# Splitting a bias into bf16 parts on three partitions instead of through DRAM, with a new order of the first stage

### What is the reference?

```python
def L0_ffn(x):                       # per unit of 256 tokens
    n1 = layernorm(x, w, b)
    rw = gating(n1, smha_sim, smha_gates)
    q, k, v = (einsum('btc,ech,bte->bth', n1, w_, rw) for w_ in (q_proj, k_proj, v_proj))
    attn = softmax(causal(q @ k.T * scale)) @ v
    hs = x + einsum('bth,ehc,bte->btc', attn, o_proj, rw)
    n2 = layernorm(hs, w2, b2)
    rw2 = gating(n2, moe_sim, moe_gates)
    return hs + einsum(gelu(n2 @ w1[e]), w2, rw2)
# then L1_cond (one expert per unit, silu) and L1_ffn's router: the end of stage A
...
def L2_ffn(x):
    logits = (einsum('tzd,ed->tze', x, phi_w) + phi_b).reshape(t, z, 64, 32)   # phi_b: 2048 values
    D, C = softmax(logits, axis=3), softmax(logits, axis=2)
    ...
# L3_cond: w_bot[b] = sum over g of y[b, g] * weight[g] * mask, then x @ w_bot[b] + bias
```

### Which lines change?

In the kernel before, phi_b lies as 128 x 16 in SBUF. GpSimd splits it there, stores the parts to a DRAM scratch and loads them back, once into phib3 on three partitions and once into selPx. In the kernel after, phi_b is loaded three times over, on partitions 0 to 2, 2,048 columns each. Steps PHA (cast), PHB (times a column of 0 or 1) and PHC (subtract) run on half the columns at a time, once per half and level of the split, and leave in each partition its own part. At the end of stage A one cast fills phib3, and selPx is filled from phib3 directly. TensorE's first LG waits for GpSimd's phib_ready in place of the DMA. The lists of stage A are changed on PE, ACT, DVE and POOL; those of stage B stay. The diff has the beginning of each list, POOL's in full, and all else in full.

```diff
@@ ORDER_A: the orders of stage A @@
     "PE": """
-    COND.0 NT0.0 LOG0.0 GTR0.0 COND.1 SPR0.0 NT0.1 QK.0 LOG0.1 SC.0 VT.0 PT.0 GTR0.1 AT.0 SPR0.1 COND.2 O1.0
-    QK.1 VT.1 SC.1 NT1.0 NT0.2 LOG1.0 MH0.0 PT.1 MH1.0 LOG0.2 AT.1 GTR1.0 SPR1.0 O1.1 MOE.0 GTR0.2 NT1.1 UG0.0
-    SPR0.2 LOG1.1 COND.3 UG1.0 MH0.1 MH1.1 DN.0 NT0.3 QK.2 L1G.0 LOG0.3 SC.2 GTR1.1 VT.2 SPR1.1 PT.2 GTR0.3 AT.2
-    COND.4 MOE.1 SPR0.3 UG0.1 O1.2 UG1.1 QK.3 DN.1 NT1.2 SC.3 L1G.1 NT0.4 LOG1.2 VT.3 PT.3 MH0.2 GTR1.2 MH1.2
-    AT.3 LOG0.4 SPR1.2 O1.3 MOE.2 GTR0.4 NT1.3 UG0.2 SPR0.4 LOG1.3 COND.5 UG1.2 MH0.3 MH1.3 DN.2 NT0.5 QK.4
-    L1G.2 GTR1.3 LOG0.5 SPR1.3 VT.4 SC.4 MOE.3 PT.4 GTR0.5 UG0.3 AT.4 SPR0.5 COND.6 O1.4 UG1.3 QK.5 DN.3 NT1.4
...
+    COND.0 NT0.0 LOG0.0 GTR0.0 SPR0.0 COND.1 QK.0 NT0.1 VT.0 LOG0.1 SC.0 PT.0 AT.0 GTR0.1 SPR0.1 COND.2 O1.0
+    QK.1 NT1.0 VT.1 SC.1 LOG1.0 NT0.2 MH0.0 PT.1 MH1.0 LOG0.2 AT.1 GTR1.0 SPR1.0 O1.1 MOE.0 GTR0.2 NT1.1 UG0.0
+    SPR0.2 LOG1.1 COND.3 UG1.0 MH0.1 DN.0 MH1.1 QK.2 L1G.0 GTR1.1 NT0.3 SC.2 SPR1.1 LOG0.3 VT.2 PT.2 MOE.1 AT.2
+    GTR0.3 UG0.1 COND.4 SPR0.3 O1.2 UG1.1 NT0.4 QK.3 LOG0.4 DN.1 NT1.2 SC.3 L1G.1 LOG1.2 VT.3 PT.3 GTR0.4 MH0.2
+    AT.3 MH1.2 GTR1.2 COND.5 SPR1.2 O1.3 MOE.2 SPR0.4 NT1.3 UG0.2 LOG1.3 NT0.5 UG1.2 MH0.3 LOG0.5 QK.4 DN.2
+    GTR1.3 MH1.3 L1G.2 GTR0.5 SC.4 VT.4 SPR1.3 PT.4 COND.6 AT.4 MOE.3 SPR0.5 UG0.3 O1.4 UG1.3 QK.5 DN.3 NT1.4
...
     "ACT": """
-    AF0.0 GX0.0 GTR0.0 RW0.0 RW1.0 AF0.1 QKC.0 EX.0 GX0.1 VC.0 PTC.0 GTR0.1 RW0.1 RW1.1 QKC.1 VC.1 AF1.0 AF0.2
-    EX.1 GU0.0 PTC.1 GX1.0 GU1.0 GTR1.0 GX0.2 GTR0.2 AF1.1 SI0.0 RW0.2 RW1.2 SI1.0 GU0.1 GU1.1 AF0.3 GX1.1 DN.0
-    QKC.2 LX.0 GTR1.1 EX.2 VC.2 GX0.3 PTC.2 GTR0.3 RW0.3 SI0.1 RW1.3 SI1.1 QKC.3 DN.1 AF1.2 AF0.4 LX.1 EX.3
...
+    AF0.0 GX0.0 GTR0.0 RW0.0 RW1.0 QKC.0 AF0.1 VC.0 EX.0 GX0.1 PTC.0 GTR0.1 RW0.1 RW1.1 QKC.1 AF1.0 VC.1 EX.1
+    AF0.2 PTC.1 GU0.0 GX1.0 GU1.0 GTR1.0 GX0.2 GTR0.2 AF1.1 SI0.0 RW0.2 RW1.2 SI1.0 GU0.1 DN.0 GU1.1 GX1.1 QKC.2
+    GTR1.1 AF0.3 LX.0 EX.2 VC.2 PTC.2 GX0.3 GTR0.3 SI0.1 RW0.3 RW1.3 SI1.1 AF0.4 QKC.3 DN.1 AF1.2 GX0.4 LX.1
...
     "DVE": """
-    LN0.0 NH0.0 GA0.0 GB0.0 GE0.0 LN0.1 S8A0.0 NH0.1 S8A1.0 GA0.1 MXA.0 GB0.1 GE0.1 S8B0.0 S8B1.0 S8A0.1 LN0.2
+    LN0.0 NH0.0 GA0.0 GB0.0 GE0.0 LN0.1 S8A0.0 S8A1.0 NH0.1 GA0.1 MXA.0 GB0.1 GE0.1 S8B0.0 S8B1.0 LN0.2 S8A0.1
     S8A1.1 LN1.0 NH0.2 NH1.0 MXA.1 GA1.0 GB1.0 GA0.2 S8B0.1 GE1.0 S8B1.1 GB0.2 S8M0.0 S8M1.0 GE0.2 LN1.1 NH1.1
-    X1.0 HM0.0 GA1.1 LN0.3 S8A0.2 HM1.0 S8A1.2 NH0.3 GB1.1 GE1.1 LA.0 L1.0 GA0.3 MXA.2 GB0.3 GE0.3 S8M0.1 S8M1.1
-    S8B0.2 S8B1.2 X1.1 LN0.4 S8A0.3 NH0.4 HM0.1 S8A1.3 LN1.2 HM1.1 NH1.2 MXA.3 LA.1 GA1.2 GB1.2 L1.1 GE1.2
-    S8B0.3 S8B1.3 S8M0.2 GA0.4 S8M1.2 GB0.4 LN1.3 GE0.4 NH1.3 X1.2 HM0.2 GA1.3 LN0.5 S8A0.4 HM1.2 S8A1.4 NH0.5
...
+    X1.0 HM0.0 GA1.1 LN0.3 S8A0.2 HM1.0 S8A1.2 GB1.1 NH0.3 GE1.1 LA.0 MXA.2 L1.0 GA0.3 S8M0.1 S8M1.1 GB0.3 GE0.3
+    X1.1 S8B0.2 S8B1.2 LN0.4 HM0.1 S8A0.3 NH0.4 S8A1.3 LN1.2 HM1.1 NH1.2 GA0.4 GB0.4 LA.1 MXA.3 GE0.4 GA1.2 L1.1
+    GB1.2 GE1.2 S8B0.3 S8B1.3 S8M0.2 S8M1.2 LN1.3 NH1.3 X1.2 LN0.5 S8A0.4 NH0.5 GA1.3 HM0.2 GB1.3 S8A1.4 HM1.2
+    GE1.3 GA0.5 GB0.5 GE0.5 LA.2 MXA.4 L1.2 S8M0.3 S8M1.3 S8B0.4 S8B1.4 X1.3 LN0.6 S8A0.5 NH0.6 HM0.3 S8A1.5
...
     "POOL": """
-    RA0.0 RG0.0 RA0.1 RG0.1 PH.0 W.0 WA.0 W.1 WA.1 RA0.2 W.2 RA1.0 WA.2 W.3 WA.3 W.4 WA.4 RG1.0 W.5 WA.5 RG0.2
-    W.6 PX.0 WA.6 RA1.1 W.7 WA.7 RG1.1 RA0.3 RG0.3 RA0.4 RA1.2 RG1.2 RG0.4 RA1.3 RG1.3 RA0.5 RG0.5 RA0.6 RA1.4
-    RG1.4 RG0.6 RA1.5 RG1.5 RA0.7 RG0.7 RA1.6 RG1.6 RA1.7 RG1.7""",
+    RA0.0 RG0.0 RA0.1 RG0.1 PHA.0 PHB.0 PHC.0 PHA.1 PHB.1 RA0.2 PHC.1 RA1.0 PHA.2 PHB.2 PHC.2 PHA.3 PHB.3 RG1.0
+    PHC.3 W.0 RG0.2 WA.0 PX.0 W.1 RA1.1 WA.1 W.2 WA.2 RA0.3 RG1.1 W.3 WA.3 W.4 WA.4 W.5 WA.5 W.6 RG0.3 WA.6 W.7
+    WA.7 RA0.4 RA1.2 RG0.4 RG1.2 RA1.3 RA0.5 RG1.3 RG0.5 RA0.6 RA1.4 RG1.4 RG0.6 RA1.5 RA0.7 RG1.5 RG0.7 RA1.6
+    RG1.6 RA1.7 RG1.7""",
@@ -323,8 +324,6 @@
         self.mask_ready = sem("mask_ready")
         self.b_loaded = sem("b_loaded")
         self.phib_ready = sem("phib_ready")
-        self.parts_stored = sem("parts_stored")
-        self.parts_loaded = sem("parts_loaded")
         self.yr_ready = sem("yr_ready")
         self.yn_ready = sem("yn_ready")
         self.zn_stats = sem("zn_stats")
@@ -554,9 +553,9 @@
         varz = [tb([P, K]) for _ in range(U)]
         uT = [tb([P, K, P]) for _ in range(U)]
 
-        phib = sb("phib", [P, 16])[:, :]
-        phib_parts = sb("phib_parts", [P, 3, 16], BF16)
-        phib_d = nc.dram_tensor("phib_scratch", (3, 2 * HALF), BF16).ap()
+        phib = xacc[0:3, :, :].rearrange("p s d -> p (s d)")
+        phib_t = wb3[0:3, :, :].rearrange("p b d -> p (b d)")
+        phib_h = w3y[0:3].rearrange("p b d -> p (b d)")[:, 0:HALF // 2].bitcast(BF16)
         nmd = tb([P, 16])
         nmd3 = [tb([P, P], BF16) for _ in range(2)]
         mdT = [tb([64, P], BF16) for _ in range(2)]
@@ -992,7 +991,7 @@
                         if st_ < 2:
                             pe.wait_ge(s.uC_ready, at(b))
                             if b == 0:
-                                pe.wait_ge(s.parts_loaded, 16)
+                                pe.wait_ge(s.phib_ready, 1)
                             else:
                                 pe.wait_ge(s.eD_ready, at(b - 1, 8, 6 + c))
                         else:
@@ -2012,15 +2011,20 @@
                     if n == f"RG{g}":
                         pool.wait_ge(s.ss_ready, nth("DVE", "GA0 GA1", f"GA{g}.{b}"))
                         G.tensor_tensor(grn[g][u], gss[g][u], half_neg, ALU.pow).then_inc(s.rn_ready, 1)
-                if n == "PH":
-                    pool.wait_ge(s.b_loaded, 16 * len(b_loads))
-                    for j in range(3):
-                        G.tensor_copy(phib_parts[:, j, :], phib)
-                        pool.drain()
-                        if j < 2:
-                            G.tensor_tensor(phib, phib, phib_parts[:, j, :], ALU.subtract)
-                            pool.drain()
-                    pool.dma_start(phib_d.rearrange("j (p q) -> p j q", q=16), phib_parts[:, :, :]).then_inc(s.parts_stored, 16)
+                half = slice(HALF * (b // 2), HALF * (b // 2) + HALF)
+                if n == "PHA":
+                    if b == 0:
+                        pool.wait_ge(s.consts_bf, 1)
+                        pool.wait_ge(s.b_loaded, 16 * len(b_loads))
+                    pool.drain()
+                    G.tensor_copy(phib_h, phib[:, half])
+                if n == "PHB":
+                    pool.drain()
+                    G.tensor_scalar(phib_t, phib_h, cpart[0:3, b % 2:b % 2 + 1], None, ALU.mult)
+                if n == "PHC":
+                    pool.drain()
+                    G.tensor_tensor(phib[:, half], phib[:, half], phib_t, ALU.subtract)
+                    pool.drain()
                 if n == "PX":
                     pool.wait_ge(s.consts_bf, 1)
                     G.tensor_copy(selPx[0:64], con("selP").unsqueeze(1).to_broadcast([64, ST, P]))
@@ -2045,11 +2049,11 @@
             for c in range(2):
                 G.memset(nmd3[c], 0.0)
             G.memset(mc3, 0.0)
+            G.tensor_copy(phib3, phib)
+            pool.drain()
             G.memset(xacc[:, :, :], 0.0)
             pool.drain().then_inc(s.phib_ready, 1)
-            pool.wait_ge(s.parts_stored, 16)
-            pool.dma_start(phib3, phib_d).then_inc(s.parts_loaded, 16)
-            pool.dma_start(selPx[64:67].rearrange("k a p -> k (a p)"), phib_d).then_inc(s.selp_loaded, 16)
+            pool.dma_start(selPx[64:67].rearrange("k a p -> k (a p)"), phib3).then_inc(s.selp_loaded, 16)
 
             def step_b(n, b):
                 u = b % 2
@@ -2164,7 +2168,7 @@
         "l1w2": v[l1 + "w2"].reshape(4, P, P).transpose(1, 0, 2),
         "l1b1": v[l1 + "b1"].reshape(4, P).T, "l1b2": pairs,
         "l1g": np.stack([v[l1 + "gamma"], v[l1 + "beta"]], 1),
-        "phiC": phi, "phib": v["L2_ffn_phi_b"].reshape(P, 16),
+        "phiC": phi, "phib": np.broadcast_to(v["L2_ffn_phi_b"][None], (3, 2048)),
         "expert_w": ew, "expert_b": eb,
         "w3": v["L3_cond_weight"].transpose(2, 0, 1), "mask3": v["L3_cond_mask"].T, "bias3": v["L3_cond_bias"].reshape(P, 1),
         "Wq": v[l3 + "Wq"], "Wqs": v[l3 + "Wq"][:, swap], "Wk": v[l3 + "Wk"], "Wks": v[l3 + "Wk"][:, swap],
```

More of the change, by code:

```diff
@@ L119 @@
-    L1G.2 GTR1.3 LOG0.5 SPR1.3 VT.4 SC.4 MOE.3 PT.4 GTR0.5 UG0.3 AT.4 SPR0.5 COND.6 O1.4 UG1.3 QK.5 DN.3 NT1.4
-    SC.5 L1G.3 NT0.6 LOG1.4 VT.5 PT.5 MH0.4 AT.5 MH1.4 GTR1.4 LOG0.6 SPR1.4 O1.5 MOE.4 NT1.5 GTR0.6 UG0.4 LOG1.5
-    SPR0.6 COND.7 UG1.4 MH0.5 DN.4 MH1.5 GTR1.5 QK.6 L1G.4 SPR1.5 NT0.7 SC.6 VT.6 PT.6 LOG0.7 MOE.5 AT.6 GTR0.7
-    UG0.5 SPR0.7 O1.6 UG1.5 QK.7 DN.5 NT1.6 SC.7 L1G.5 LOG1.6 VT.7 PT.7 MH0.6 AT.7 MH1.6 GTR1.6 SPR1.6 O1.7
+    COND.0 NT0.0 LOG0.0 GTR0.0 SPR0.0 COND.1 QK.0 NT0.1 VT.0 LOG0.1 SC.0 PT.0 AT.0 GTR0.1 SPR0.1 COND.2 O1.0
@@ L123 @@
```

(31 more changed lines are left out.)

### Where does the old version spend its time?

The page is one execution under the profiler, slowest core; times in us unless marked ns, Lnnn a source line. Parts: engine busy times, 40 slices in busy tenths (PEclk is TensorE's granted clock), DMA queues, the critical chain, the costliest instruction groups (busy, mean ns, idle before and its releaser), DMA issues.

```text
span 1239.8 us, 18224 instructions
## 1 busy us (share of the span) xinstructions
PE 1075.0 (87%) x6758; PEld 768.3 (62%) x6758; DVE 768.8 (62%) x1821; ACT 523.4 (42%) x839; POOL 152.9 (12%) x165
## 2 busy tenths in 40 slices
PE   1687999999766999999999984879999999999765
PEld 1575888888554666667666543646657666666432
DVE  3457556554373478877877897255485676766532
ACT  1234354453451345744565421224445456453420
POOL 0275011100010000000000011012022021121000
PEclk8788999999876999999999987889899999999986
DMA  9000000000020130111120001100000000000000
GB/s 322 24 1 1 14 14 14 15 14 13 1 103 1 52 119 1 52 51 52 44 76 1 1 1 46 59 1 1 1 6 1 6 1 6 5 1 6 6 5 4
DMA packets 13096, 35.25 MB, mean 28 GB/s; under 512 B 3738, under 2 KB 7498, under 8 KB 12240
## 3 DMA queue, kind: packets, MB, share of 16 engines
q1 hardware_dynamic: 12624, 32.61, 7.5%
q10 hardware_dynamic: 288, 1.44, 0.3%
q0 software_dynamic: 96, 0.04, 0.0%
HBM read 33.02 MB, written 1.06 MB: 27 GB/s over the span
## 4 chain that ended last, share of the span: by engine, by line
PE 62%; issue 20%; DVE 8%; ACT 3%; POOL 2%; POOLq 2%; DVEq 2%; ACTq 0%
PE ps L1096 5%; PE ps L1084 4%; PE ps L1026 4%; PE ps L1001 4%; PE ps L981 3%; PE ps L818 3%; PE ps L974 3%; PE ps L966 3%; PE ps L1236 3%; PE ps L1137 2%; PE ps L1157 2%; PE ps L1175 2%; PE ps L828 2%; PE ps L864 2%; PE ps L852 1%
## 5 line engine op out<-in xcount | busy, mean ns | idle before, releaser
L1893 DVE TENSOR_REDUCE arena<-ps 128x8 f32<-128x2048 f32 x32 | 73.3, 2290 | 34.0 <-PE ps L1137 33.9
L1441 ACT ACTIVATE arena<-ps 128x2048 f32<-128x2048 f32 x32 | 60.1, 1878 | 55.4 <-PE ps L1161 55.4
L1084 PE MATMUL ps<-uR,arena 128*128 128x256 f32 x256 | 75.5, 389 | 0.0
L1001 PE MATMUL ps<-arena,uR 128*128 128x512 f32 x128 | 70.4, 632 | 5.3 <-ACT arena L1387 5.0
L1026 PE MATMUL ps<-arena 128*128 128x128 f32 x512 | 67.0, 286 | 4.9 <-DVE xacc L1816 4.8
L1236 PE MATMUL ps<-arena 128*128 128x512 f32 x128 | 65.1, 632 | 6.0 <-DVE xacc L1967 4.9
L1026 PEld LDWEIGHTS ps<-arena 128*128 128x128 f32 x512 | 63.7, 199 | 9.2 <-DVE xacc L1816 5.8
L1096 PE MATMUL ps<-arena 128*128 128x256 f32 x256 | 63.5, 394 | 6.1 <-DVE arena L1874 4.6
L1414 ACT ACTIVATE arena<-ps 128x512 f32<-128x512 f32 x64 | 37.7, 597 | 60.0 <-PE ps L1085 59.9
L1096 PEld LDWEIGHTS ps<-arena 128*128 128x128 f32 x256 | 47.7, 193 | 20.5 <-issue 7.8
L818 PE MATMUL ps<-arena 128*128 128x256 f32 x256 | 58.5, 386 | 0.0
(11 more groups left out here) (376 smaller groups left out, 2393.1 us busy)
## 6 DMA issues: line engine op xcount, KB each, us to landing
arena<-in_skills SPq DMA_DIRECT2D x16, 768.0 KB, 5.6
arena<-in_expert_w SPq DMA_DIRECT2D x2, 2048.0 KB, 8.2
arena<-in_l_experts SPq DMA_DIRECT2D x8, 386.5 KB, 3.1
arena<-in_consts_b ACTq DMA_DIRECT2D x1, 1408.0 KB, 8.2
x2R<-in_x SPq DMA_DIRECT2D x8, 128.0 KB, 2.7
arena<-in_L_w SPq DMA_DIRECT2D x2, 512.0 KB, 9.5
arena<-in_phiC SPq DMA_DIRECT2D x1, 1024.0 KB, 9.6
arena<-in_expert_b SPq DMA_DIRECT2D x1, 1024.0 KB, 5.0
```

What stands on the lines that cost most here:

```text
L1001: mm(high[:, c, :], uR[:, b, k * P:(k + 1) * P], phiC[:, col:col + 512], start=True, stop=False)
L1084: mm(o, phiC[:, st_ * P:(st_ + 1) * P], uR[:, b, :], start=True, stop=False)
L1441: av(pexp[:, t, gp].rearrange("p c h t -> p (c h t)"), scores[:, :, :].rearrange("p c t -> p (c t)"), ACT.Exp, scale=SCALE3).then_inc(s.sc ...
L1893: V.tensor_reduce(nm[:, k, :, 2 * gp:2 * gp + 2], scores[:, :, :].rearrange("p c (h t) -> p c h t", h=2), X, ALU.max, negate=True).then_in ...
```

### How fast was the old version?

| | value |
|---|---|
| median of 3 runs | 1244.67 us (1241.76 to 1245.44) |
| time of the profiled execution, and its span | 1241.76 us, 1239.8 us |
| PE, DVE, ACT, POOL busy | 1075.0, 768.8, 523.4, 152.9 us |
| busy of PE in stage A's last 202 us | 185.32 us |
| mean granted TensorE clock | 0.93 of full speed |

### What was expected?

TensorE was taken to bound the first stage once the pipeline is full, losing time during the fill. The sum was 1244.7 - 4 + 1 = 1241.7; the prediction was 1241.5 us, 8 in 10 between 1232 and 1251.

### What happened to the run time?

New time over old: 1.0106, so slower.

The kernel takes 1257.2 us (1254.5 to 1258.8) against 1244.0 us (1241.8 to 1245.4): the ratio is 1.0106, 95% interval 1.0082 to 1.013. It is slower by 13 us, with a range given of 1232 to 1251. Spans of the profiled executions: 1255.5 us after, 1239.8 us before.

The account below looks back on a forecast made before the run.

Parts of the forecast that it names:

- 4 us won: While the first stage's pipeline fills: an earlier gate power shortens TensorE's wait, taking 4 us off 1244.7 us.
- 1 us of it given back: First stage: unit 1's logits behind unit 0's V block and w3 work delaying later gates add 1 us.
- The removed DRAM round trip is off the path: Load of the split bias: issued at 350.28 us, first read at 420.9 us, so removing it wins nothing.
- The splitting costs 19 us of GpSimd work: Bias splitting on three partitions: cast and multiply about 0.9 us each, subtraction 2.35, some 4.8 with drains, four times.
- The gate power of unit 0 comes 4 us earlier: Pipeline fill, unit 0, part 1: five cheaper steps ahead of GpSimd's power; TensorE's 8.52 us gap shrinks by 4 us.
- The w3 work, moved to 95 to 140 us, delays later gates by 1 to 3 us: First stage, after the new order moves GpSimd's w3 sums: later gates come 1 to 3 us later.
- The steady part stays within 2 us either way: First stage from 145 to 347 us, TensorE busy 185.32 of 202 us: new order changes at most 2 us.
- The way to slower that I named: W3 steps, 15 us ahead of unit 3's gate power, delay TensorE 2 to 3 us per unit; about 1250; slower 0.26.

### Why was the prediction wrong?

The kernel became 13 us slower because GpSimd's wide operations, those of the new splitting and the w3 sums pushed behind it (steps W and WA, 1,024 columns each), block VectorE's small gate instructions on which TensorE waits, and because the new order of the other engines adds about 5 us (4.7 and 5.8 in two comparisons); what the new lists win while the pipeline fills, 7.7 us, the new splitting takes back. In the kernel after, three 16-column gate instructions of unit 1, part 1 that take 0.18 us alone took 1.3 to 2.3 us, each until the 1,024-column operation on GpSimd ended; the gates of unit 1 took 13.8 us instead of 5.3, and TensorE stood still for 5.3 us and ran at a granted clock of 0.83 in that stretch. With seven of the w3 steps left out, those gates took 4.8 us and the kernel 1250.9 us instead of 1257.2; with the old lists on TensorE, ScalarE and VectorE as well, 1244.2 us in the median of ten executions, five of them at 1242.1 to 1242.7 us and four at 1247.9 to 1249.5.

The forecast was a sum: 4 us won, 1 us of it given back, and nothing in the steady part. At the start of unit 2's queries the kernel was 0.4 us behind instead of 4 ahead, between the queries of unit 2 and unit 3 it lost 8.3 us, in the rest of stage A 5.8, and behind stage A 1.2. The steps one by one:

- The removed DRAM round trip is off the path: right. In the kernel before, its load was issued 70 us ahead of the first reader, and stage B lost only 1.2 of the 15.7 us that the span grew by.
- The splitting costs 19 us of GpSimd work: undersized. Cast, multiply and subtraction take 1.03, 2.84 and 2.34 us, 24.8 us for the four rounds without the drains between them, because I took the multiply's price from a fill. A fill reads nothing; it is no price for a multiply that turns bf16 into f32.
- The gate power of unit 0 comes 4 us earlier, and the gap before its transpose shrinks by as much: wrong. It came 0.2 us earlier (89.05 instead of 89.22 us), since the five steps ahead of it last 11 us as the five old ones did, and the gap was 8.09 instead of 8.52 us. I had also misread TensorE's list: the gate logits of unit 0, part 1 (LOG1.0) still stand behind the V projection of unit 1 (VT.1), and only the transpose NT1.0 moved ahead of it; what VectorE computes for the power from these logits came at 87.35 instead of 86.23 us. The lists alone would have given the gain. With the old splitting under the new lists that power started at 82.41 us, the gap was 4.47 us, the gates of unit 1, part 0, off which the w3 sums had moved, took 3.1 instead of 8.8 us, and the queries of unit 2 started at 116.0 us, 7.7 us ahead of the kernel before. The new splitting took 8.1 us back.
- The w3 work, moved to 95 to 140 us, delays later gates by 1 to 3 us: right in place, wrong in size and in mechanism. I counted only how long a power waits in GpSimd's queue. The power of unit 1, part 1 came 4.0 us later than before and VectorE's gates began 0.7 us later; with the powers moved ahead of three of the w3 steps the gates started 3.2 us earlier and still took 13.6 us, and the kernel took 1253.8 us. What I left out is that GpSimd's wide operations hold up VectorE's instructions while they run: 8.3 us were lost between the queries of unit 2 and those of unit 3, and leaving out the seven steps gave 6.5 of them back. Fills of about the same length on GpSimd, which read nothing, left the gates at 4.8 us; the kernel still took 1254.7 us with them, as the next gates, of unit 3, were then held up instead. The sign of it stood in the trace of the kernel before, where one such instruction took 2.32 us at 92.16 us while a w3 add of 2.34 us ran from 92.12; I had read GpSimd's timeline there, but not VectorE's beside it.
- The steady part stays within 2 us either way: wrong. It lost 5.8 us. With the old lists on TensorE, ScalarE and VectorE the same stretch took 198.1 and 197.0 us in two kernels, with the new ones 201.2 to 202.8 us in five. In the kernel after, both parts of it are there: TensorE was busy 182.3 instead of 179.9 us with the same 1,148 matmuls, at a granted clock of 0.94 instead of 0.96, and idle 20.5 instead of 17.1 us (150.4 to 347.4 us before, 159.1 to 361.9 after). Which moved words cost this was not tried.
- The way to slower that I named, to 1250 us: w3 steps in a row ahead of the gate power of unit 3 hold up TensorE in two or three units. The place was right and the mechanism was not. GpSimd was through with those steps and had stood idle for 3.52 us when that power started at 142.25 us; the steps cost where they lay over the gates of unit 1, and TensorE stood 5.29 us before one transpose. The forecast also left out the splitting and the new order, and fell short by 7 us.

In sum, from the kernel before to the one after, at the end of stage A: new lists in the fill -7.7 us, new splitting +7.7, the stretch between the queries of unit 2 and of unit 3, where the w3 steps lie over the gates, +8.8, steady part +5.7, which is the measured +14.5. The numbers are differences of the kernel with the new lists and the old splitting against its neighbours: its queries of unit 2 start at 116.0 instead of 123.7 us, its stage A ends at 354.2 instead of 361.9, the stretch takes 35.5 instead of 26.7 us, and the steady part 202.7 instead of 197.0. Each is from one profiled execution and can be off by about 1 us. Leaving out the seven steps gave back 6.5 us of the stretch. The runs do not say how much the gates of unit 3, which took 7.1 us instead of 3.2 under the last three w3 steps, have of the 8.8, nor how the splitting's part divides between waiting powers and blocked gates.

### What carries over to other kernels?

Work on GpSimd is not free because GpSimd has time: ask which VectorE chain will run at the same moment, and put wide GpSimd operations that read SBUF where VectorE has no chain of small instructions that TensorE waits for. Cutting them narrower may help too; it was not tried here. Look for it in durations, not in idle time: compare the maximum of a line with its median, and lay the two engines' timelines beside each other. Price an operation from a row of the same operation and types; a fill is no measure for a multiply.

### What did the hardware show that I had not expected?

- A 16-column VectorE instruction with two SBUF inputs took up to 2.33 us while a GpSimd add of 1,024 columns ran, and 0.17 us while fills ran. One with one input was held by both (1.32 us by a product, 0.33 us by a fill, 0.17 us alone). Instructions with one of their inputs in PSUM kept their time: the 1,024-column products (L1645 and L1649 of the kernel after) took 1.21 to 1.22 us in the six cases that ran beside a wide GpSimd operation, and 1.21 to 1.23 us in the others.
- GpSimd's multiply of 1,024 bf16 columns by a per-partition scalar to f32 took 2.84 us on three partitions, more than the two-input f32 subtraction (2.34 us), while the cast took 1.03 us.
- The splitting on three partitions takes GpSimd 24.8 us of operations where the one on 128 partitions took about 1 us (five operations of 0.2 us): what counts is columns, and 128 x 16 has 16 of them. The subtraction of 3 x 1,024 took 2.34 us, and the w3 add of 128 x 1,024 took 2.35.
